# Dense chains of a graph network: node columns copied by ScalarE, and the residual added ahead of the second copy

## The diff under test

In `a2l` and `bl` ScalarE copies the node columns right behind its copy of the table columns, and VectorE has no drain there. The waits for VectorE's drain are left out where a chain has none. In every chain VectorE's addition comes ahead of its second drain, where it has both (`g1l`).

```diff
@@ dense_chain, sync
                     if B is not None and is_window(w):
-                        sp.wait_ge(s_v, w + 1)
+                        if B.drain_v is not None:
+                            sp.wait_ge(s_v, w + 1)
                         if B.drain_a is not None:
                             sp.wait_ge(s_a, w + 1)
@@ dense_chain, tensor, product2
                     pe.wait_ge(s_turned2, w + 1)
-                    wait(pe, s_v, w - 1)
+                    if B.drain_v is not None:
+                        wait(pe, s_v, w - 1)
                     if B.drain_a is not None:
                         wait(pe, s_a, w - 1)
@@ dense_chain, vector
                 for t in range(STEPS):
-                    if B is not None and is_window(t - T2 - 2):
-                        drain2(t - T2 - 2)
                     if A is not None and is_window(t - T1 - 2):
                         add(t - T1 - 2)
+                    if B is not None and B.drain_v is not None and is_window(t - T2 - 2):
+                        drain2(t - T2 - 2)
                     if prepare is not None and group_at(t) is not None:
@@ a2l
-            def drain_v2(dve, ps, w, tile):
-                return dve.tensor_copy(nodes[:, w, 0:2], ps[:, 64:66])
-
             def drain_a2(act, ps, w, tile):
-                return act.activation(tile[:, 0:66], ps[:, 0:66], ACT.Copy)
+                act.activation(tile[:, 0:66], ps[:, 0:66], ACT.Copy)
+                return act.activation(nodes[:, w, 0:2], ps[:, 64:66], ACT.Copy)
@@ bl
-            def drain_vb(dve, ps, w, tile):
-                return dve.tensor_copy(nodes[:, w, 0:2], ps[:, 258:260])
-
             def drain_ab(act, ps, w, tile):
-                return act.activation(tile[:, 0:258], ps[:, 0:258], ACT.Copy)
+                act.activation(tile[:, 0:258], ps[:, 0:258], ACT.Copy)
+                return act.activation(nodes[:, w, 0:2], ps[:, 258:260], ACT.Copy)
```

More of the change, by code:

```diff
@@ L2665, in gnn_kernel @@
             ], None, prepare, norm=False, after_prepare=with_bias, fold=fold_attention, second=Step(
-                sources=[(y3, 0, P), (y3, P, P)], weights=[W[:, 0, :], W[:, 1, :]], width=66, drain_v=drain_v2, drain_a=drain_a2,
+                sources=[(y3, 0, P), (y3, P, P)], weights=[W[:, 0, :], W[:, 1, :]], width=66, drain_a=drain_a2,
                 table=tables[66], table_width=66, through=ACT.Relu))
@@ L2744, in gnn_kernel @@
                 first=Step(sources=[(h64, 0, 64)], weights=[W1], width=256, ones_row=True),
-                second=Step(sources=[(x3, 0, P), (x3, P, P)], weights=[W[:, 0, :], W[:, 1, :]], width=260, drain_v=drain_vb, drain_a=drain_ab,
+                second=Step(sources=[(x3, 0, P), (x3, P, P)], weights=[W[:, 0, :], W[:, 1, :]], width=260, drain_a=drain_ab,
                             table=tables[258], table_width=258))
```

## The program it belongs to

```python
# layer 0: two attention steps, then a dense step
h = relu(gat(x, W1, att_src1, att_dst1, b1))
h = gat(h, W2, att_src2, att_dst2, b2)          # needs h @ W2 (64) and two logits per node
x = layernorm(x + h @ Wf + bf)
# layer 1: two attention heads
for W, a in ((W1, a1), (W2, a2)):               # x @ W (2 x 128) and two logits per head and node
    h = x @ W
    s_l, s_r = h @ a[0, :C], h @ a[0, C:]
    ...
x = layernorm(x + concat(heads))
# layer 2: dot-product attention;  layer 3: two graph convolutions
x = layernorm(x + attention(x) @ Wo + bo)
x = layernorm(x + gcn(x))                       # begins with x @ W1 (128 columns)
```

## Baseline

| what | value |
|---|---|
| time, median of 3 runs | 8935.06 us (8927.5 to 8939.72) |
| profiled execution, span from first to last instruction | 8929.5 us |
| mean granted TensorE clock, share of full speed | 0.737 |
| PE, VectorE (DVE), ScalarE (ACT), GpSimd (POOL) busy | 66%, 65%, 51%, 67% |
| products of `a2l`, first to last start | 2239.9 to 2338.5 us |
| products of `bl`, first to last start | 3626.3 to 3766.7 us |
| products of `g1l`, first to last start | 6505.0 to 6643.3 us |

### Profiler output for the unedited kernel

The page is one execution under the profiler, slowest core; times in us unless marked ns, Lnnn a source line. Parts: engine busy times, 40 slices in busy tenths (PEclk is TensorE's granted clock), DMA queues, the critical chain, the costliest instruction groups (busy, mean ns, idle before and its releaser), DMA issues. The chain is left out here.

```text
span 8929.5 us, 139064 instructions
## 1 busy us (share of the span) xinstructions
PE 5901.4 (66%) x32642; PEld 4121.6 (46%) x32642; DVE 5834.8 (65%) x17509; ACT 4580.0 (51%) x14026; POOL 5943.1 (67%) x6034
## 2 busy tenths in 40 slices
PE   5786567877688788477776788888864444433336
PEld 3443345554455555344443455555553333333335
DVE  8998788888599888566666688998862222211113
ACT  6897533333377676233333377777743333333332
POOL 7897377776577675177774266666647777577773
PEclk9998877777587777777777888898875555555557
DMA  1333244454244443244443366666612222111111
GB/s 47 112 116 106 73 131 137 133 135 111 67 106 106 114 100 88 73 133 132 132 132 103 131 176 177 178 180 178 176 64 53 53 53 53 39 27 27 27 27 40
DMA packets 518718, 903.15 MB, mean 101 GB/s; under 512 B 149411, under 2 KB 258877, under 8 KB 517564
## 3 DMA queue, kind: packets, MB, share of 16 engines
q0 software_dynamic: 226304, 550.69, 23.4%
q1 hardware_dynamic: 291644, 343.69, 12.7%
HBM read 820.41 MB, written 73.07 MB: 100 GB/s over the span
## 5 line engine op out<-in xcount | busy, mean ns | idle before, releaser
L1324 POOL DMA_INDIRECT all_Y<-table,all_row x3328 | 3270.9, 983 | 1450.5 <-issue 977.6
L1898 POOL DMA_INDIRECT all_Y<-table,all_row x1664 | 1570.0, 944 | 549.6 <-issue 506.4
L1914 PE MATMUL g1e_ps_u<-all_Y,g1e_onehot 128*128 128x128 f32 x1664 | 428.6, 439 | 618.0 <-DMA all_Y<-table,all_row 460.5
L1377 PE MATMUL be_ps_u<-all_Y,be_onehot 128*128 128x258 f32 x1664 | 665.1, 558 | 252.8 <-DVE all_acc L1612 246.5
L1914 PE MATMUL g2e_ps_u<-all_Y,g2e_onehot 128*128 128x64 f32 x1664 | 406.5, 426 | 639.5 <-DMA all_Y<-table,all_row 566.7
L1942 DVE TENSOR_TENSOR all_acc<-all_acc,g1e_ps_u 128x128 f32 x832 | 238.7, 287 | 809.8 <-PE g1e_ps_u L1914 703.6
L1942 DVE TENSOR_TENSOR all_acc<-all_acc,g2e_ps_u 128x64 f32 x832 | 183.6, 221 | 864.5 <-PE g2e_ps_u L1914 758.1
L1377 PE MATMUL a1e_ps_u<-all_Y,a1e_onehot 128*128 128x264 f32 x1664 | 708.7, 556 | 4.4 <-DVE all_acc L1612 2.7
L1914 PEld LDWEIGHTS g1e_ps_u<-all_Y,g1e_onehot 128*128 128x128 f32 x1664 | 370.3, 327 | 676.1 <-issue 350.4
L1914 PEld LDWEIGHTS g2e_ps_u<-all_Y,g2e_onehot 128*128 128x128 f32 x1664 | 370.5, 328 | 675.5 <-issue 348.7
L1377 PEld LDWEIGHTS be_ps_u<-all_Y,be_onehot 128*128 128x128 f32 x1664 | 407.2, 272 | 476.0 <-issue 345.2
(11 more groups left out here) (557 smaller groups left out, 15956.6 us busy)
## 6 DMA issues: line engine op xcount, KB each, us to landing
all_Y<-table,all_row POOLq DMA_INDIRECT x4992, 2.5
a1e_place_row<-places_dst SPq DMA_DIRECT2D x104, 256.0 KB
a2e_place_row<-places_dst SPq DMA_DIRECT2D x104, 256.0 KB
be_place_row<-places_src SPq DMA_DIRECT2D x104, 256.0 KB
te_place_row<-places_src SPq DMA_DIRECT2D x104, 256.0 KB, 4.1
all_Y<-lows_dst SPq DMA_DIRECT2D x98, 256.0 KB
all_Y<-codes_dst SPq DMA_DIRECT2D x98, 256.0 KB
all_acc<-lows_src SPq DMA_DIRECT2D x98, 256.0 KB
```

What stands on the lines that cost most here:

```text
L1324: pool.indirect_dma_start(out=rows[:, r, k, :], out_offset=None, in_=table, in_offset=bass.IndirectOffsetOnAxis(ap=order.row[:, t * 8 + k: ...
L1377: pe.matmul(ps_u[k % 4][:, 0:R], onehot[b][:, k, :], rows[:, t % RING, k, WEIGHT0:value_c0 + HC] if dot else summand[:, b, k, :], start=Tr ...
L1898: pool.indirect_dma_start(out=rows[:, r, k, :], out_offset=None, in_=table, in_offset=bass.IndirectOffsetOnAxis(ap=order.row[:, t * 8 + k: ...
L1914: last = pe.matmul(ps_u[u][:, k * width:(k + 1) * width], onehot[b][:, k, :], rows[:, r, k, :], start=True, stop=True)
```

## Measured

Change in run time: -0.53%.

| what | before | after |
|---|---|---|
| time, median of 4 runs | 8932.17 us (8927.5 to 8939.72) | 8878.45 us (8874.91 to 8884.33) |
| ratio, after to before | | 0.9947, 95% interval 0.9933 to 0.9961 |
| span of the profiled execution | 8929.5 us | 8877.5 us |
| `a2l`, first to last start of a product | 98.6 us | 77.4 us |
| `bl`, the same | 140.4 us | 107.7 us |

The kernel is 53.7 us faster. `a2l` gives 21.2 us and `bl` 32.7 us, together 53.9 us; `g1l` gives nothing. The lines in the new kernel: L2202 and L2172 are the products of the second and first step, L2279 the addition, L2628, L2630 and L2632 the three large steps of VectorE's preparation in `a2l`, L2648 GpSimd's addition of the bias there.

What follows compares the result with a forecast made beforehand. The prediction took PE to be held up by VectorE's late copies in a2l and late additions in bl. With stages separated by barriers, gains add up: 27 + 30 + 1 = 58 us, giving 8877 us, between 8856 and 8902 us.

Steps and rivals of the forecast that it cites:

- `bl`, forecast 30 us: Chain with both steps: without VectorE's copy the addition to the residual is early; about 26 us, perhaps 4 us more.
- 26 us of PE's waits for the addition: In bl, PE loses 0.54 us a window, 27 us over 50 windows, waiting for VectorE's addition; about 26 us should go.
- perhaps 4 us at the normalization: In bl, a possible further gain of 4 us at the normalization, beside about 26 us from the earlier addition.
- `a2l`, forecast 27 us: First chain: PE's 30.8 us idle before its products should go, less some 4 us: about 27 us.
- PE would then run window behind window at about 1.2 us: In a2l, with the copy on ScalarE, VectorE prepares groups without waiting and PE needs about 1.2 us a window.
- the 4 us for the two store buffers and ScalarE's longer step: In a2l, some 4 us of the 30.8 us that the two store buffers and longer ScalarE step may take back.
- `g1l`, forecast 1 us: In g1l only the order changes and VectorE, busy 89.5 of 95 us, keeps its work: about 1 us.
- The way to the other side: ScalarE stalls on a store buffer, delaying turned copies PE needs in a2l and bl: near 8945 us; no separate chance given.

## Review

### Why the prediction was right, and where it was not

**The total.** 8877 us was forecast, 8878.45 us was measured: 58 us less were expected and 53.7 us came. The main cause is that two waits went away, each of which had tied PE to a small VectorE copy: `a2l` fell from 98.6 to 77.4 us and `bl` from 140.4 to 107.7 us, and their 53.9 us are the whole gain. That the total came within 1.5 us is partly luck: `a2l` brought 5.8 us less than forecast, `bl` 2.7 us more, and the median before, of one run more, lay 2.9 us lower.

**`bl`, forecast 30 us, measured 32.7 us.** The step, that VectorE's addition to the residual came late because a copy that waits for ScalarE stood ahead of it, was right: PE's wait in front of its first products, 26.3 us over the stage, is 5.9 us in the trace after, and none of it lies in the steady part. It was told too simply, though, as a matter of order. With the addition moved ahead of the copy and nothing else, `bl` took 125.6 us: 14.8 us, not 30. In that run VectorE's copy was still tied to ScalarE's (it stood 1.19 us in one step), a group's preparation began only afterwards, and so the next step's addition came late. With the new order and the copy kept on VectorE but freed of that wait, `bl` took 104.4 us; with a further, unbound copy of 0.16 us a window on VectorE in the changed kernel it took 105.2 us against 107.7 us. So the copy's time was worth nothing, the order 14.8 us, and the wait behind it some 21 us more. The wait freed under the old order was not run.

The size was met by a sum that was put together otherwise. The forecast took 26 us of PE's waits for the addition and perhaps 4 us at the normalization. Those waits fell by 20.4 us, and PE's idle time in front of the transposes of normalized windows only from 8.2 to 6.2 us. The larger remainder is that PE's own busy time fell from 103.7 to 93.4 us for the same 448 instructions, at a granted clock of 0.91 and 0.90: without the pauses one window's records run into the next, and a window of the steady part took 1.65 us in place of 2.37, 0.72 us less, where the idle time shown was 0.49 us. The forecast had no term for that.

**`a2l`, forecast 27 us, measured 21.2 us.** That PE stands because the copy it needs is made behind VectorE's preparation was right: the idle time in front of the products, 33.0 us in 85 us of the stage and nearly all without a named cause in the trace, became 2.4 us in 70 us. The step that failed is the next one, that PE would then run window behind window at about 1.2 us; it took 77.4 / 50 = 1.55 us a window. (The 27 us were not made from these 1.2 us: 50 windows at 1.2 us are 60 us, 38 us less than before. They are the idle time of unnamed cause, 30.8 us, less 4 us.) The prediction had allowed the 4 us for the two store buffers and ScalarE's longer step. They are not what was missing: ScalarE's waits for a store were 4.1 us in the stage, 4.8 us before, and PE's for ScalarE's copies 2.3 us. What set the pace was VectorE itself, busy 34.6 of 35 us from 2245 us on, and PE's transposes waited 14.1 us for GpSimd's step that follows its work. Freed from the copies, VectorE starts the first large instruction of each group's preparation 0.06 us after GpSimd has begun to add the bias of the group before, and this instruction, 1.49 us alone, then takes 4.17 us. Eight times 2.68 us are 21.4 us. With GpSimd's addition cut from 2.89 to 0.72 us, and nothing else changed, the same instruction took 2.01 us and `a2l` 59.7 us, 1.19 us a window. So PE's 1.2 us were right, and the collision held back some 17 us of the 17.7.

Before the change this large instruction never met GpSimd's: while GpSimd added, VectorE made copies or waited to, so the idle time that was removed had also kept the two apart. But the same hold-up stands once in the trace before, ahead of the first product, on a small VectorE instruction that takes 0.22 us when GpSimd is idle:

```profile
2235.04 2.87 POOL L2646 TENSOR_TENSOR all_Y<-all_Y,a_bias 128x1280 f32<-128x1280 f32 x1 [45.44 <-DVE all_Y L2630]
2235.14 2.85 DVE L2484 TENSOR_TENSOR a_tmp<-a_W,a_avec 128x64 f32<-128x64 f32 x1 [0.25 <-DMA a_avec<-in_L_gnn_att_dst]
...
2238.28 0.22 DVE L2484 TENSOR_TENSOR a_tmp<-a_W,a_avec 128x64 f32<-128x64 f32 x1
```

It ended 0.08 us after GpSimd's addition. So the trace on hand could have warned of the collision.

The Trainium skill states the rule of such a hold-up in "SBUF — State Buffer", section "Who interferes with whom": a VectorE instruction with two inputs in SBUF contends with a GpSimd instruction that reads SBUF, and whichever comes second is blocked until the first has ended. The trace agrees: the instruction that took 4.17 us has both inputs in SBUF and started second, and the later one of the same shape, with GpSimd idle, took 1.49 us.

**`g1l`, forecast 1 us, measured 0.** It took 138.3 us in both profiles; VectorE was busy 89.5 of 95 us before and 89.3 after, which leaves its order little to give; and the stage took 135.9 to 137.8 us in the other five runs, so 1 us could not have been seen.

**The way to the other side**, ScalarE stalling on a store with two copies still to do, did not come about: 50 more copies of 0.19 us on ScalarE left it busy 27.7 of 70 us in `a2l`. The time named for it, 8945 us, does not come out of its terms either: 1.5 us a window in `a2l` is less than the 1.97 us of before, and with 0.3 us a window more in `bl` the sum is about 8926 us.

### What to carry to other kernels

A small copy can be dear by what it waits for and by where it stands in an engine's order, while its own time, as here, is worth nothing; look whether the engine that makes it has long work behind it, and whether another engine waits for either. An exchange of order did less here than cutting a wait: an engine that is tied to a second one in each step can't get ahead for its long work. And when an engine is freed to run ahead, ask which other engine it will now run beside: idle time may have kept two apart that disturb each other. An instruction that is now and then many times as long as its like, as the one of 2.85 us among those of 0.22 us, is the sign to look for.

### What the runs showed of the hardware

A VectorE instruction (two inputs of 1280 columns in SBUF, 1.49 us alone) that started 0.06 us after a GpSimd addition took 4.17 us when that addition took 2.89 us, and 2.01 us when it took 0.72 us: it was held up by 2.68 and 0.52 us, most of GpSimd's time, and not slowed in proportion. A product of 64 columns, 0.22 us alone, took 2.85 us when it started 0.10 us after such an addition of 2.87 us, 2.50 us when it started 0.45 us after one, and 0.72 us beside one of 0.72 us; each time it ended 0.08 us after GpSimd. GpSimd's own instruction kept its time, 2.89 us beside VectorE's against 2.90 us before.

TensorE's granted clock stayed at 0.50 (1.2 GHz) over a chain with PE busy 64.9 of 100 us, and was 0.52 with 54.2 of 70 us; in the run with GpSimd's addition cut to one window of five it was 0.50 while PE was busy 18.7 of 20 us, and 0.81 on average, between 1.2 and 2.4 GHz, in the 20 us that followed.
